# Down weights read once and summed in the tail; ternary quarters in the freed key half; attention weights in four rooms; low parts all on GpSimd

## The chip, the cores and the metric

The kernel runs on the 8 cores of one Trainium2 chip. Every core executes the same program on two of the 16 batch items, reads all weights itself, and talks to no other core. The metric is the device time of the slowest of the eight cores, in microseconds (us). The kernel before takes 290.06 us, the median of three runs (289.53 to 290.88).

## What is computed

One block of three parts, each added to the running rows x of shape (16, 64, 512), with 16 heads of 32. The first part is a cross attention of the 64 rows of an item on 1601 context rows. The second is an attention of the 64 rows on each other, where `x @ wq.T` is reshaped to heads without a transpose, so that a "head" is four rows of one item. The third is a gated network whose weights are rounded to three values (ternary) and whose rows are rounded to 8 bits.

```python
def weight_quant(w):
    scale = 1.0 / clip(mean(abs(w)), 1e-05)          # one number over the whole matrix
    return clip(round(w * scale), -1.0, 1.0) / scale

def bitlinear(x, w):
    return einsum('bsi,oi->bso', act_quant(x), weight_quant(w))

x = x + xattn(layernorm(x), ctx, ctx, mask, ...)     # softmax over 1601 context rows
x = x + attn(layernorm(x), ...)                      # rope at one fixed position: a gain on q and k
x = x + bitlinear(silu(bitlinear(x, w_gate)) * bitlinear(x, w_up), w_down)
```

The mean of |w| needs a whole matrix of 2048 x 512 (4 MB) before one of its entries can be rounded.

## The kernel before, in words

*Fills.* A core's context, 2 x 1601 rows, is projected to keys and values by 58 fills. A fill is one bank of accumulators: the products high x high, low x high (L349, L350) and high x low (L354) of rows and weights that were split into a high and a low part. Its result is copied out on ScalarE (L635, L663) or VectorE.

*Phases.* The heads go in halves, so there are four phases, (item, half). In each the scores of four groups are formed on TensorE (L401), VectorE masks them and takes maxima (L827), ScalarE takes the exponentials (L707), VectorE divides by their sums (L836), TensorE transposes the four probability matrices (`pe_turn`, L416), ScalarE and VectorE copy them out ("lay", L682 and L686), and TensorE multiplies them with the values in a burst of small matmuls (`pe_weigh`, L440). Transpose i of a phase waits until copy i-1 has been laid.

*What sets the order.* The table PHASES (L101 to 124), written by hand, lists these steps phase by phase with the fills between them; each engine walks it and issues its own share, in this order. An instruction stands behind all earlier ones of its engine.

*The three large weights* come in quarters of 1 MB. Each is read twice. The first read goes through a ring of three buffers (`up_in`, `gate_in`) or the key buffer, and ScalarE sums |w| (`act_sum`, L702). "total" and "mean" reduce the sums over partitions (through TensorE) to a scale. The second read brings the quarter back. POOL (GpSimd) multiplies it by the scale and adds a constant that rounds in float32 (`pool_ternary`, L1113). Then either ScalarE subtracts the constant ("round", L748) and VectorE clips (L963), or VectorE does both in two steps (L966, L968). A room is a buffer that quarters share: a load waits until the quarter before it in the room has been rounded. Gate and up are through before the tail. Down's four quarters are read again in the tail.

*Loads.* All loads are issued by SP, in program order: a load whose room is not free holds back every load behind it. The list after the ring is: gate and up quarters, biases, `aw_xo` and `aw_v`, `aw_k`, `aw_q`, `aw_o` (L1179), v's way through memory (L1210, L1215), down's quarters (L1218).

*The tail* starts behind the last burst. TensorE multiplies with `aw_xo` (L486), transposes the normalised rows h, and projects them with the split weights `aw_v`, `aw_k`, `aw_q` (L497), in this order. Their low parts are made by POOL (`aw_v`, `aw_k`; L1254) and VectorE (`aw_q`; L804). v is stored to memory and read back by four loads into the layout v2, which turns rows into keys of a head. Scores (L540), maxima and subtraction (L1029, L1031), exponentials (L766), transposes (L549), p·v (L560), the output projection (L486 with `aw_o`) and the add to x (L915) follow; then 8-bit rounding, gate and up (L588), silu, and down (L604). `pe_warm` (L471) issues matmuls on constants whose results nobody reads.

```python
PHASES = {                                           # L101
    (1, 1): [("scores", 0), ("total", 1), ("down sum", 2), ("fill", 45), ("mean", 1), ("scores", 1), ("fill", 46),
             ("down sum", 3), ("scores", 2), ("fill", 47), ("scores", 3), ("round", 0), ("exp", 0), ("fill", 48), ("exp", 1),
```

## Time and profile before

| | before |
|---|---|
| profiled execution | 291.55 us |
| span of the slowest core (5) in it | 289.5 us |
| spans of the eight cores | 276.1 to 289.5 us |
| TensorE busy on core 5 | 263.4 us (91%) |
| VectorE busy | 169.1 us (58%) |
| ScalarE busy | 143.3 us (49%) |
| GpSimd (POOL) busy | 43.7 us (15%) |
| moved by DMA on core 5 | 43.95 MB |
| chain that ended last | PE 67%, DMA 8%, issue 7%, DVE 7% |

The span is the time from a core's first to its last instruction; the execution's own time holds 2.05 us more. Shares are averages over stages with different limits, and a busy TensorE may run at half of its clock. So the numbers above say that TensorE carries most of the path, and not where it waits; that is read from its timeline, from the idle time ahead of an instruction and from what ended it.

### The profile page before, as it was taken

Reading aid. Unit: us, or ns where it says so; the run is one execution under the profiler, and the core shown is the slowest. Engines: PE = TensorE matmul, PEld = TensorE weight load, DVE = VectorE, ACT = ScalarE, POOL = GpSimd, SP = SyncE. Lnnn points to the kernel's source line nnn. Section 1 sums busy time; section 2 is a strip of 40 time slices with the busy share of each in tenths; the row PEclk is TensorE's granted clock in tenths of the full one; section 3 lists DMA queues with packets and bytes.
Section 4 is the critical chain, followed back from the end, with each engine's and each line's share of the span. In section 5 each row is a group of like instructions: output and inputs, shape, how many; then the busy total and the mean of one; then the engine's idle time right before and its main releaser. Section 6 shows DMA issues by size and latency. Waiting matters only on the chain.

```text
span 289.5 us, 5730 instructions; the slowest of 8 cores (276.1 to 289.5 us)
## 1 busy us (share of the span) xinstructions
PE 263.4 (91%) x2421; PEld 198.4 (69%) x2421; DVE 169.1 (58%) x360; ACT 143.3 (49%) x183; POOL 43.7 (15%) x40
## 2 busy tenths in 40 slices
PE   6898999999999999999999998899935998796895
PEld 2777876987758888777788766688834776472344
DVE  1555767653478543346644573653599447767792
ACT  3556476973315855214799635655022434161741
POOL 1110100000000000000000005200761543365010
PEclk9799999999999999999999999689975999999799
DMA  5999991002050323079950366259476192790001
GB/s 130 291 309 248 371 292 59 0 3 72 2 143 1 94 55 93 2 234 280 297 209 2 104 194 164 121 153 268 161 250 261 59 388 102 172 414 32 2 0 36
DMA packets 14856, 43.95 MB, mean 152 GB/s; under 512 B 3824, under 2 KB 7664, under 8 KB 10864
## 3 DMA queue, kind: packets, MB, share of 16 engines
q1 hardware_dynamic: 14832, 43.60, 47.8%
q8 instruction: 19, 0.31, 0.5%
q14 instruction: 5, 0.04, 0.0%
HBM read 43.07 MB, written 0.52 MB: 151 GB/s over the span
## 4 chain that ended last, share of the span: by engine, by line
PE 67%; DMA 8%; issue 7%; DVE 7%; SPq 4%; ACT 3%; POOL 3%; POOLq 0%; DVEq 0%; ACTq 0%
PE PS L349 16%; PE PS L350 14%; PE PS L354 14%; PE PS L416 8%; DMA wk_raw<-in_xw_k 5%; PE PS L401 5%; PE PS L440 4%; DMA aw_q<-in_aw_q 3%; PE PS L588 3%; SPq L1122 2%; POOL down_in L1113 2%; PE PS L459 1%; PE PS L604 1%; DVE prob L827 1%; ACT prob L707 1%
## 5 line engine op out<-in xcount | busy, mean ns | idle before, releaser
L349 PE MATMUL PS<-wv_hi,c_hi 128*128 128x512 f32 (+1 forms) x104 | 45.0, 433 | 5.1 <-issue 5.1
L349 PE MATMUL PS<-c_hi,wk_hi 128*128 128x512 f32 (+2 forms) x128 | 46.0, 366 | 3.0 <-ACT c_hi L693 2.3
L350 PE MATMUL PS<-c_hi,wk_lo 128*128 128x512 f32 (+2 forms) x128 | 43.8, 348 | 0.0
L350 PE MATMUL PS<-wv_hi,c_lo 128*128 128x512 f32 (+1 forms) x104 | 42.8, 412 | 0.0
L354 PE MATMUL PS<-c_lo,wk_hi 128*128 128x512 f32 (+2 forms) x128 | 34.2, 349 | 0.0
L354 PE MATMUL PS<-wv_lo,c_hi 128*128 128x512 f32 (+1 forms) x104 | 33.9, 408 | 0.0
L827 DVE CUSTOM_DVE_ANT_0 prob<-PS,nmask,nmax 128x402 f32<-128x402 f32 x48 | 27.7, 633 | 10.4 <-PE PS L401 10.2
L1113 POOL TENSOR_SCALAR again<-again,wscale 128x2048 f32<-128x2048 f32 x5 | 11.3, 2272 | 142.9 <-DMA again<-in_w_gate 142.9
L349 PEld LDWEIGHTS PS<-c_hi,wk_hi 128*128 128x128 f32 x128 | 24.7, 193 | 11.9 <-issue 4.2
L349 PEld LDWEIGHTS PS<-wv_hi,c_hi 128*128 128x128 f32 (+1 forms) x104 | 20.2, 194 | 14.8 <-issue 6.6
L635 ACT ACTIVATE v_sb<-PS 128x512 f32<-128x512 f32 (+1 forms) x20 | 11.9, 597 | 35.1 <-PE PS L354 34.9
L416 PE MATMUL PS<-ident,prob 128*128 128x128 f32 (+1 forms) x208 | 25.7, 275 | 2.3 <-DVE prob L836 2.1
L707 ACT ACTIVATE prob<-prob,nmax 128x1608 f32<-128x1608 f32 x16 | 26.1, 1633 | 1.6 <-DVE nmax L827 1.6
L416 PEld LDWEIGHTS PS<-ident,prob 128*128 128x128 f32 (+1 forms) x208 | 23.2, 140 | 5.0 <-DVE prob L836 2.8
L350 PEld LDWEIGHTS PS<-c_hi,wk_lo 128*128 128x128 f32 x128 | 24.8, 194 | 2.2
L354 PEld LDWEIGHTS PS<-c_lo,wk_hi 128*128 128x128 f32 x128 | 22.7, 192 | 2.9
L354 PEld LDWEIGHTS PS<-wv_lo,c_hi 128*128 128x128 f32 (+1 forms) x104 | 20.0, 192 | 5.5
L350 PEld LDWEIGHTS PS<-wv_hi,c_lo 128*128 128x128 f32 (+1 forms) x104 | 20.3, 195 | 4.5
L804 DVE TENSOR_TENSOR c_lo<-c_raw,c_hi 128x1024 fp32r<-128x1024 f32 (+2 forms) x16 | 15.4, 989 | 11.9 <-ACT c_hi L693 11.9
L682 ACT ACTIVATE probT<-PS 128x1024 f32<-128x1024 f32 x16 | 16.4, 1026 | 11.5 <-PE PS L416 11.3
L663 ACT ACTIVATE kT<-PS,bk_col 128x512 f32<-128x512 f32 (+2 forms) x24 | 13.7, 579 | 16.5 <-PE PS L354 16.5
L471 PE MATMUL PS<-ones 128*128 128x512 bf16 x69 | 19.1, 423 | 1.0 <-POOL ones L1226 1.0
(198 smaller groups left out, 381.9 us busy)
## 6 DMA issues: line engine op xcount, KB each, us to landing
c_raw<-in_ctx SPq DMA_DIRECT2D x8, 512.0 KB, 6.6
gate_in<-in_w_gate SPq DMA_DIRECT2D x4, 1024.0 KB, 19.8
...
down_in<-in_w_down SPq DMA_DIRECT2D x4, 1024.0 KB, 10.5
...
```

The costliest lines, as they stand in the source:

```text
L349: pe.matmul(psum, lh, rh, start=(half == 0 and i == 0), stop=False)
L350: pe.matmul(psum, ll, rh, start=False, stop=False)
L354: last = pe.matmul(psum, lh, rl, start=False, stop=(half == 1 and i == n - 1))
L401: mm = pe.matmul(PS[S * h:S * h + S, i, 0:SW], qT[rows, HG * s + h, b, :], kT[rows, HG * s + h, n * SW:(n + 1) * SW], start=True, stop=True)
L416: mm = pe.transpose(PS[0:keys.stop - keys.start, c // 4, c % 4 * P:(c % 4 + 1) * P], prob[s][i][:, keys], ident[:, :])
L471: pe.matmul(PS[:, bank, :].rearrange("p (a n) -> p a n", a=2), halves[:, 0:P], halves.unsqueeze(1).to_broadcast([P, 2, 2 * P]), start=True ...
L663: ins = eng.activation(dst, src, ACT.Identity, bias=bk_col[:, i:i + 1])
L682: ins = eng.activation(dst[:, 0:8, :].rearrange("p c n -> p (c n)"), PS[:, 0:2, :].rearrange("p j n -> p (j n)"), ACT.Copy)
L707: act.activation(prob[s][i][:, 0:S2W], prob[s][i][:, 0:S2W], ACT.Exp, scale=-1.0, bias=nmax[:, i, SB - 1:SB], accum_out=rsum[:, i:i + 1]). ...
L804: dve.tensor_tensor(lo, raw, hi.bitcast(F32), ALU.subtract).then_inc(ready, 1)
L827: dve.tensor_tensor_reduce(prob[s][i][:, keys], PS[:, i, 0:SW], nmask[:, keys], 1.0, nmax[:, i, n - 1:n] if n else BIG, ALU.add, ALU.min, ...
L1113: pool.tensor_scalar(raw, raw, wscale[:, i:i + 1], MAGIC, ALU.mult, ALU.add).then_inc(w_scaled, 1)
```

## The change

It has four parts.

1. *Down is read once.* The four loads of down in the phases go, and so do "down sum" and "mean 2" there. In the tail ScalarE sums the quarters that wait for their rounding (`act_down_sum`; its written output lands in the room of the ternary result and is overwritten later), the mean is formed ahead of p·v (`pe_weight_sum(pe, 2)`, `dve_mean`), and POOL scales after that.
2. *The second read of gate and up.* Its first three quarters follow the up quarters through the ring; ScalarE rounds them in phase (1,0), into the half of the key buffer that no later fill writes, free once the scores of (1,0) are formed. Quarters 3 to 7 go through two rooms, `keys` and `first`. Which engine rounds which quarter is dealt anew in ROUNDED_ON_ACT.
3. *Attention weights.* `aw_k` and `aw_q` get the room of the second context tile and are read ahead of `aw_xo` and `aw_v`; `aw_o` is read behind v's way through memory. Key and query are projected ahead of value. The low part of `aw_q` goes to POOL as well.
4. One `pe_warm` of the tail, ahead of the scores (6 matmuls), is gone, and others write to another bank.

What stands in the table and in the functions of the tail (pieces of the diff):

```diff
-AGAIN_AT = ((0, 1, 0, 1), (2, 3, 0, 1))
 TERNARY = [(i, q) for i in range(3) for q in range(QUARTERS)]
-ROUNDED_ON_ACT = {(0, 0), (1, 1), (1, 3), (2, 1), (2, 3)}
-IN_RING = QUARTERS + 2
+ROOMS = ["ring", "ring", "ring", "keys", "first", "keys", "first", "keys"]
+ROUNDED_ON_ACT = {(0, 0), (0, 1), (0, 2), (0, 3), (1, 0), (2, 2), (2, 3)}
+IN_RING = QUARTERS + 3
...
+    (1, 0): [("scores", 0), ("fill", 34), ("up sum", 0), ("fill", 35), ("scores", 1), ("up sum", 1), ("mean", 0), ("fill", 36),
...
+    (1, 1): [("scores", 0), ("total", 1), ("fill", 45), ("mean", 1), ("scores", 1), ("fill", 46), ("round", 3), ("scores", 2),
...
-            pe_project_split(pe, 4, "v", qkv_done["v2p"])
-            pe_project_split(pe, 6, "k", qkv_done["k2p"])
+            pe_project_split(pe, 4, "k", qkv_done["k2p"])
             for bank, cols in zip(Q_BANKS, D_HALVES):
                 pe_project_split(pe, bank, "q", qkv_done["q2p"], cols)
-
-            pe.wait_ge(v_biased, 1)
-            pe_warm(pe, 6, 4)
...
+            pe_weight_sum(pe, 2)
             pe.wait_ge(v2_loaded, 16 * 2 * B)
             pe.wait_ge(v2_ones, 1)
...
+        def act_down_sum(act, q):
+
+            act.wait_ge(raw_loaded["down"][q], 16)
+            if q >= 2:
+
+                act.wait_ge(wpart_ready, 2 * QUARTERS + q - 1)
+            act.activation(tern(2, q % 2), down_in[q][:, :], ACT.Abs,
+                           accum_out=wpart[:, 2, q:q + 1]).then_inc(wpart_ready, 1)
...
         def act_tail(act):
-            act_aw_high(act, "k", (1, 3))
+            act_high(act, aw_loaded["q"], 16, aw_hi["q"][:, :, :], aw["q"][:, :, :], aw_hi_ready["q"])
             copy_half(act, "act", h_turned, hT_half, hT_ready)
-            act.wait_ge(pv_done, 2 * G)
-            act_high(act, aw_loaded["q"], 16, aw_hi["q"][:, :, :], aw["q"][:, :, :], aw_hi_ready["q"])
             act_sqrt(act, 1)
             act_table(act, 0, ACT.Exp)
+            act.wait_ge(pv_done, 2 * G)
+            for q in range(QUARTERS):
+                act_down_sum(act, q)
...
-            dve_aw_low(dve, "q")
...
+            dve_total(dve, 2)
+            dve_mean(dve, 2)
...
+            for n in range(IN_RING):
+                if n >= RING:
                     sp.wait_ge(wpart_ready, QUARTERS + n - RING + 1)
-                elif n == IN_RING:
-                    sp.wait_ge(qk_done, 16 * (2 * B - 1))
-                elif n > IN_RING:
-                    sp.wait_ge(wpart_ready, QUARTERS + n)
+                i, q = (1, n) if n < QUARTERS else (0, n - QUARTERS)
                 raw, loaded, count = summed(n)
-                i, q = divmod(n, QUARTERS)
-                sp.dma_start(raw, (w_up, w_down)[i][:, q * FF:(q + 1) * FF]).then_inc(loaded, 16)
-
-            def load_again(i, q):
-                if again_before(i, q):
-
-                    e, count = rounded(*again_before(i, q)[-1])
-                    sp.wait_ge(w_rounded[e], count)
-                sp.dma_start(raw_quarter(i, q), (w_gate, w_up)[i][:, q * FF:(q + 1) * FF]).then_inc(
-                    raw_loaded["again"][AGAIN_AT[i][q]], 16)
+                sp.dma_start(raw, (w_gate, w_up)[i][:, q * FF:(q + 1) * FF]).then_inc(loaded, 16)
...
+            def load_raw(n):
+                i, q = TERNARY[n]
+                raw, loaded, count = raw_quarter(i, q)
+                before = [m for m in range(n) if ROOMS[m] == ROOMS[n]]
+                if before:
+
+                    e, rounds = rounded(*TERNARY[before[-1]])
+                    sp.wait_ge(w_rounded[e], rounds)
+                sp.dma_start(raw, (w_gate, w_up)[i][:, q * FF:(q + 1) * FF]).then_inc(loaded, 16)
...
+            sp.wait_ge(filled, AT["k", B - 1, TILES - 1, G - 1] + 1)
+            load_raw(3)
             tile_used(0)
...
+            for n in range(4, 2 * QUARTERS):
+                load_raw(n)
             sp.wait_ge(capped, 16 * 2 * B)
             load_bias("v", ab_v)
             load_bias("q", ab_q)
+            tile_used(1)
+            load_projection("k", aw_k)
+            load_projection("q", aw_q)
             tile_used(2)
             load_projection("xo", xw_o)
             load_projection("v", aw_v)
             tile_used(3)
-            load_projection("k", aw_k)
             load_bias("k", ab_k)
-            load_projection("q", aw_q)
+            load_down(0)
+            load_down(1)
             sp.wait_ge(pv_done, 2 * G)
+            load_down(2)
+            load_down(3)
             load_bias("o", ab_o)
-            load_projection("o", aw_o)
 
             sp.wait_ge(v_biased, 1)
...
-            for q in range(QUARTERS):
-                sp.dma_start(down_in[q][:, :], w_down[:, q * FF:(q + 1) * FF]).then_inc(raw_loaded["down"][q], 16)
+            load_projection("o", aw_o)
...
-            for name in ("v", "k"):
+            for name in ("k", "v", "q"):
```

On ScalarE in phase (1,0), from exponential 1's sum to the copy of transpose 3, before (`prob_i` are the probabilities of group i, `probT_i` their copied transposes, `up_in_155` to `157` the three buffers of the ring, L702 a sum, L663 the copy of a key fill):

```order
L682 ACTIVATE probT_0_139<-PS 128x1024 [waits turned]
L707 ACTIVATE prob_2_133,rsum<-prob_2_133,nmax 128x1608 [waits capped]
L663 ACTIVATE kT<-PS,bk_col 128x512 [waits filled]
L682 ACTIVATE probT_1_140<-PS 128x1024 [waits turned]
L707 ACTIVATE prob_3_134,rsum<-prob_3_134,nmax 128x1608 [waits capped]
L702 ACTIVATE up_in_156,wpart<-up_in_156 128x2048 [waits summed_loaded1]
L663 ACTIVATE kT<-PS,bk_col 128x512 [waits filled]
L682 ACTIVATE probT_2_141<-PS 128x1024 [waits turned]
L702 ACTIVATE up_in_157,wpart<-up_in_157 128x2048 [waits summed_loaded2]
L663 ACTIVATE kT<-PS,bk_col 128x322 [waits filled]
L682 ACTIVATE probT_3_142<-PS 128x1024 [waits turned]
```

and after the change (lines have moved by one; L756 is a rounding, here of the first three gate quarters, written into the key buffer kT):

```order
L681 ACTIVATE probT_0_139<-PS 128x1024 [waits turned]
L706 ACTIVATE prob_2_133,rsum<-prob_2_133,nmax 128x1608 [waits capped]
L662 ACTIVATE kT<-PS,bk_col 128x512 [waits filled]
L756 ACTIVATE kT<-up_in_156 128x2048 [waits w_scaled,qk_done]
L681 ACTIVATE probT_1_140<-PS 128x1024 [waits turned]
L706 ACTIVATE prob_3_134,rsum<-prob_3_134,nmax 128x1608 [waits capped]
L662 ACTIVATE kT<-PS,bk_col 128x512 [waits filled]
L756 ACTIVATE kT<-up_in_157 128x2048 [waits w_scaled]
L681 ACTIVATE probT_2_141<-PS 128x1024 [waits turned]
L662 ACTIVATE kT<-PS,bk_col 128x322 [waits filled]
L681 ACTIVATE probT_3_142<-PS 128x1024 [waits turned]
```

The sums of down quarters 0 and 1 (in `up_in_156` and `up_in_157`), ahead of copies 2 and 3, have gone; two roundings stand ahead of copies 1 and 2.

On VectorE in phase (1,1), from the first division to the copies of transpose 2, before (L963 clips what ScalarE rounded, L966 and L968 round and clip a quarter; L686 and L687 are VectorE's share of laying):

```order
L963 TENSOR_SCALAR tern_gate<-tern_gate 128x2048 [waits w_rounded_act]
L966 TENSOR_SCALAR tern_gate<-kT 128x2048 [waits w_scaled]
L968 TENSOR_SCALAR tern_gate<-tern_gate 128x2048 [waits w_rounded_dve]
L686 COPY probT_1_144<-PS 128x512 [waits turned]
L687 COPY probT_1_144<-PS 65x128
L834 RECIPROCAL rinv<-rsum 128x1 [waits exp_done]
L836 TENSOR_SCALAR prob_3_138<-prob_3_138,rinv 128x1608 [waits rinv_ready]
L966 TENSOR_SCALAR tern_gate<-again_159 128x2048 [waits w_scaled]
L968 TENSOR_SCALAR tern_gate<-tern_gate 128x2048 [waits w_rounded_dve]
L686 COPY probT_2_145<-PS 128x512 [waits turned]
```

and after (L973, L979 and L981 are the same three steps):

```order
L845 TENSOR_SCALAR prob_1_136<-prob_1_136,rinv 128x1608 [waits rinv_ready]
L973 TENSOR_SCALAR kT<-kT 128x2048 [waits w_rounded_act]
L685 COPY probT_0_143<-PS 128x512 [waits turned]
L686 COPY probT_0_143<-PS 65x128
L843 RECIPROCAL rinv<-rsum 128x1 [waits exp_done]
L845 TENSOR_SCALAR prob_2_137<-prob_2_137,rinv 128x1608 [waits rinv_ready]
L979 TENSOR_SCALAR kT<-raw_keys 128x2048 [waits qk_done,w_scaled]
L981 TENSOR_SCALAR kT<-kT 128x2048 [waits w_rounded_dve]
L685 COPY probT_1_144<-PS 128x512 [waits turned]
L686 COPY probT_1_144<-PS 65x128
L843 RECIPROCAL rinv<-rsum 128x1 [waits exp_done]
L845 TENSOR_SCALAR prob_3_138<-prob_3_138,rinv 128x1608 [waits rinv_ready]
L979 TENSOR_SCALAR kT<-raw_first 128x2048 [waits w_scaled]
L981 TENSOR_SCALAR kT<-kT 128x2048 [waits w_rounded_dve]
L685 COPY probT_2_145<-PS 128x512 [waits turned]
```

One clip has moved ahead of copy 0; ahead of copies 1 and 2 a quarter in two steps stands as before, but now of up (`raw_keys` is the room keys, `raw_first` the room first) instead of gate, and the clip ahead of copy 1 is gone.

On ScalarE in the tail, from the query weights' high part to the softmax, after the change (L747 is a sum over a down quarter, L775 the exponential, L778 the copy of the transposed p):

```order
L692 ACTIVATE aw_q_hi<-aw_q 128x2048 [waits aw_loaded_q]
L634 ACTIVATE hT_hi<-PS 128x256 [waits h_turned]
L716 ACTIVATE root_1_80<-root_0_79 128x1 [waits ln_step1]
L712 ACT_TABLE_LOAD
L712 ACTIVATE table_out<-ones 128x1 [waits ones_ready]
L747 ACTIVATE tern_down,wpart<-down_in_167 128x2048 [waits down_loaded0,pv_done]
L747 ACTIVATE tern_down,wpart<-down_in_168 128x2048 [waits down_loaded1]
L747 ACTIVATE tern_down,wpart<-down_in_169 128x2048 [waits wpart_ready,down_loaded2]
L747 ACTIVATE tern_down,wpart<-down_in_170 128x2048 [waits wpart_ready,down_loaded3]
L775 ACTIVATE p_191<-p_191 128x512 [waits shifted2] x2
L778 ACTIVATE pT_192<-PS 128x512 [waits turned2] x2
```

Before, L766 (now L775) followed straight behind the table load; now the four sums stand between, each with a wait for its load.

## Rows read from the trace of the kernel before

**Rows 1.** Spans and mean granted TensorE clock of two of the cores:

```profile
core 5: 289.5 us, clock 0.958
...
core 6: 276.1 us, clock 0.987
```

**Rows 2.** TensorE's timeline, core 5: start, us, engine, line, operation, [idle before <-releaser]:

```profile
158.01 1.61 PE L416 MATMUL PS<-ident,prob 128*128 128x128 f32 x13 [0.19 <-issue]
...
181.86 1.76 PE L416 MATMUL PS<-ident,prob 128*128 128x128 f32 x13 [2.12 <-DVE prob L836]
...
189.74 1.74 PE L416 MATMUL PS<-ident,prob 128*128 128x128 f32 x13
...
194.13 1.58 PE L416 MATMUL PS<-ident,prob 128*128 128x128 f32 x13
...
212.63 2.49 PE L440 MATMUL PS<-probT,v_sb 128*32 128x64 f32 x128 [2.40 <-issue]
...
220.20 0.79 PE L349 MATMUL PS<-wv_hi,c_hi 128*128 128x512 f32 x1 [5.08 <-issue]
...
224.91 0.39 PE L349 MATMUL PS<-wv_hi,c_hi 128*65 128x512 f32 x1
...
236.47 1.20 PE L497 MATMUL PS<-aw_v_hi,hT_hi 128*128 128x512 f32 x4 [0.30 <-ACT hT_hi L635]
...
242.40 0.64 PE L497 MATMUL PS<-aw_q_hi,hT_hi 128*128 128x256 f32 x4
...
253.94 1.43 PE L560 MATMUL PS<-v,pT 64*64 64x33 f32 x64
...
256.74 3.69 PE L486 MATMUL PS<-aw_o,oT 128*128 128x256 f32 x16 [0.16 <-ACT oT L774]
```

**Rows 3.** Busy time by stretch, core 5: stretch, PE, PEld, DVE, ACT, POOL, PEclk, DMA, GB/s:

```profile
184.00:190.00 6.00, 5.98 (x16) 4.71 (x17) 4.33 (x9) 2.32 (x4) 1.82 (x1) 0.50 0.01 1
```

**Rows 4.** ScalarE's timeline, core 5:

```profile
151.89 1.03 ACT L682 ACTIVATE probT<-PS 128x1024 f32<-128x1024 f32 x1 [0.45 <-PE PS L416]
...
156.90 1.02 ACT L682 ACTIVATE probT<-PS 128x1024 f32<-128x1024 f32 x1
...
176.98 1.91 ACT L748 ACTIVATE tern_gate<-again 128x2048 bf16<-128x2048 f32 x1 [3.26 <-PE PS L354]
...
251.34 0.63 ACT L766 ACTIVATE p<-p 128x512 f32<-128x512 f32 x1 [9.37 <-DVE p L1031]
```

**Rows 5.** VectorE's timeline, core 5:

```profile
173.96 0.64 DVE L827 CUSTOM_DVE_ANT_0 prob<-PS,nmask,nmax 128x402 f32<-128x402 f32 x1 [1.55 <-PE PS L401]
...
188.36 1.22 DVE L966 TENSOR_SCALAR tern_gate<-kT 128x2048 bf16<-128x2048 f32 x1
...
206.16 3.02 DVE L966 TENSOR_SCALAR tern_gate<-kT 128x2048 bf16<-128x2048 f32 x1 [8.06 <-POOL kT L1113]
...
263.19 0.41 DVE L915 TENSOR_TENSOR x_res<-PS,x_res 128x256 f32<-128x256 f32 x1
```

**Rows 6.** DMA queues of core 5, 217.0 to 217.5: packets, MB, share of engines:

```profile
q8 instruction: 1, 0.02, 20.1%
```

**Rows 7.** TensorE's timeline, core 6, the same instruction as 220.20 on core 5:

```profile
212.24 0.50 PE L349 MATMUL PS<-wv_hi,c_hi 128*128 128x512 f32 x1 [2.95 <-issue]
```

**Rows 8.** The tile kT as a target of loads, core 5, from 155 on:

```profile
DMA to landing us min/median/max: 5.6/7.5/13.2
```

**Rows 9.** POOL's timeline, core 5:

```profile
206.09 7.32 POOL L1113 TENSOR_SCALAR again<-again,wscale 128x2048 f32<-128x2048 f32 x3
...
227.59 4.97 POOL L1254 TENSOR_TENSOR aw_v_lo<-aw_v,aw_v_hi 128x512 fp32r<-128x512 f32 x4 [9.48 <-ACT aw_v_hi L693]
```

**Rows 10.** The tile v_scratch, core 5: reads with ns of one, and landing times:

```profile
L1215 SPq DMA_DIRECT2D v<-v_scratch x4: 617/620/621, 244.6 to 246.6; - x4
...
DMA to landing us min/median/max: 2.1/3.7/3.9
```

**Rows 11.** The tile down_in, core 5: landing times of its four loads:

```profile
DMA to landing us min/median/max: 7.2/10.5/14.1
```

134 lines of the change are left out of this document (62 added, 72 removed).

## The prediction

> **What bounds the kernel now.** I read the spans of the cores first: core 5 is the slowest at 289.5 us, core 6 runs the same program in 276.1 [rows 1], so some 13 us of the time are waits that only some cores have. The profiled execution took 291.55 us, 2.05 more than its longest span, and lies 1.5 above the median of 290.06; the sum below is made against the span and moved by these two at its end. Next comes TensorE's timeline on core 5, and there the idle times ahead of its instructions [rows 2]. Until the second key phase, (1,0), nothing in the program changes. Behind that, the reader is to see four places. (a) 2.12 us idle ahead of the first transpose of the last softmax phase (181.86); the granted clock behind it is 0.50, the 1.2 GHz level [rows 3], and the next transpose comes 7.9 us later instead of the 4.4 between the following two (189.74 to 194.13). (b) 2.40 us ahead of the burst of small matmuls at 212.63. (c) 5.08 us behind that burst, at 220.20. (d) The tail: from the first attention projection (236.47, called T0) 17.5 us to p·v (253.94), 20.3 to the output projection (256.74), and 26.7 to the add of its result on VectorE (263.19) [rows 2, 5].
>
> Behind (a) stands ScalarE: it waited 3.26 us with the rounding of the first gate quarter (176.98, 1.91 long), and exponential 0 had to stand behind that [rows 4], until 178.9, although its maxima were there at 174.6 (the row at 173.96 [rows 5]). Behind (b) stands VectorE: it idled 8.06 us for a quarter that POOL had to scale (206.16), and the copies that release the burst stand behind that. Place (c) names no releaser; a packet of the instruction queue runs between 217.0 and 217.5 [rows 6], and core 6 stops at the same instruction for 2.95 us [rows 7]. So I read it as instruction fetch behind 256 small instructions in 2 us, made longer where the queues are full of weights.
>
> **The change part by part.**
> *Key phase (1,0).* ScalarE loses down sum 0 ahead of the third copy at 156.90, and gets two roundings there, one of them ahead of the second copy at 151.89, where it idled 0.45 [rows 4]. All three go once over 128 x 2048 floats; I take 1.91 for each, from the rounding at 176.98. The third copy moves to 156.90 + 2 x 1.91 - 1.91 - 0.45 = 158.4 and ends 1.0 later; the fourth transpose waits for it and stood at 158.01 [rows 2]. Cost: +1.4 us. The loads of these quarters stand in SP's queue where the first down loads stood, a phase ahead of their use; were one late, each us would be one of TensorE's.
>
> *Place (a).* With that 1.4, TensorE is ready for transpose 0 at 181.86 - 2.12 + 1.4 = 181.1. ScalarE meets round 3 before exponential 0: its load is issued when the last key fill is through, at 158.01 + 1.4 + 1.6 (transpose) + 1.8 (the fill of the last 322 columns, 322/512 of the 2.8 worked out under (c)), some 162.8, and lands 6.5 later (my value, between the shortest 5.6 and the median 7.5 [rows 8]); POOL scales it in 2.4 (7.32 for three [rows 9]), ScalarE rounds 1.9: 173.6. The maxima come at 174.6 + 1.4 = 176.0, and from exponential 0 to the transpose it is 3.0 (178.9 to 181.86): 179.0, before 181.1. So the 2.12 go, and with them the half clock: transpose 1 comes 4.4 behind transpose 0, at 185.5 instead of 189.74: -4.2 us.
>
> *Ternary steps ahead of VectorE's copies.* Quarters of up now stand ahead of the copies on which transposes 2 and 3 wait. Lower bound 0 (all are there in time). Upper bound 4: VectorE's first step takes 1.22 us alone (188.36) and 3.02 beside POOL's scaling (206.16) [rows 5, 9], 1.8 more, and two such steps stand there, each with a shorter one behind it. I take +1.5, nearer to the lone row, since POOL has one quarter at a time here and not three on end.
> That collision is where the Trainium skill speaks against the change (SBUF — State Buffer, Who interferes with whom): a VectorE operation in a two-port mode and a GpSimd operation lock each other out for a whole instruction. By that rule each pair is hit whenever a scaling runs, and the sum would hold 4 instead of 1.5.
>
> *Place (b).* The copies no longer wait for a late quarter: -2.4. Behind it the burst, 2.49 long, runs at full clock: -0.5 (as a half of its instructions at half clock).
>
> *Place (c).* TensorE's instructions are the same but for one matmul, so the fetch stays, and weights are still landing there. I take core 6's 2.95 for 5.08: -2.1 (bounds 0 and the whole 5.08). The first fill behind the gap took 4.7 us (220.20 to 224.91), where a fill between transposes takes 2.8 (4.4 less a transpose): -1.9 (bound 0).
> The Trainium skill (Runtime: NRT & Kernel Launch, Instruction fetch mechanics) has the crossing of a 16 KiB block of instructions mostly hidden. By that rule the gap would be a wait on data and might go altogether; the sum would be 2.95 lower. That two cores stop at one instruction with no releaser speaks against it.
>
> *To T0:* -4.2 + 1.5 - 2.4 - 0.5 - 2.1 - 1.9 = -9.6, so T0 is 226.9.
>
> *Low parts on POOL.* The last fill starts 11.6 ahead of T0 (224.91) and ends at T0 - 8.8. Value's high part is made beside it, and POOL makes its low part (4.97 [rows 9]) from about T0 - 9.7 to - 4.7; query's high part (1.9, as the roundings, which are as large) follows the last fill's copy, ready at T0 - 6.3, its low part at T0 + 0.3. It is wanted at T0 + 3.8. Cost 0, cover 3.5; past that each us is paid. VectorE is rid of the one that it made.
>
> *Tail, value last.* Value and key took 5.93 us (236.47 to 242.40), so with query, by half of that, value ends at T0 + 8.9 and its bias step, which I take at 0.8, at 9.7. Then the store 2.1, three issue steps of 0.66 and the last read, 3.7 [rows 10]: p·v at T0 + 17.5, as before. TensorE itself is through with the softmax's transposes some 3 us earlier (the cover under the down sums, below), a longer idle than in (a). Output projection: 3.69 at full clock; at half clock by the ratio of (a), 7.9 to 4.4, it is 6.6; I take 5.0. Its weights now stand behind v2's reads in SP's queue: issued at T0 + 14.4, landed 5.6 to 7.2 later, the shortest of [rows 8, 11], at 20.0 to 21.6, while p·v needs 2.8 to reach it (253.94 to 256.74): T0 + 20.3. I take 20.6. Its end is 25.6, the add 25.8, instead of 26.7: -0.9. Before, VectorE waited there for ScalarE's rounding (the projection ended at 256.74 + 3.69 = 260.4, the add came at 263.19); now it makes both of its down quarters itself, two first steps of 1.22, two second ones that I put at half of it, and 2 for collisions, from about T0 + 19.2 to 24.9, just ahead of the add.
>
> *Down sums.* Four of 1.9 and a read-out, 8 us, stand ahead of ScalarE's softmax. ScalarE idled 9.37 there, and p·v came 2.6 behind the softmax's start (251.34 [rows 4]). From about T0 + 3 they end at T0 + 11, and p·v could follow at 13.6: 3.9 us of cover under the wait for v2. Their loads are issued from T0 - 8.8 to T0 - 6; the slowest of four took 14.1 [rows 11], T0 + 8.1, wanted at T0 + 9. POOL scales behind that in 9.8, T0 + 14.3 to 24.1. The 4 MB less to read are worth nothing by themselves; it is the waits they caused that count.
>
> *Behind the add* the 26.3 us are left as they are. Sum: -9.6 - 0.9 = -10.5, span 279.0. Core 6 has little of these waits to lose and comes out near 275. Against the median it is 279.0 + 2.05 - 1.5 = 279.6; the slowest of eight may have one more short wait, so I say 280.
>
> **Rivals.**
> *Nothing waits (17%).* The ternary steps cost 0, the output weights are in time, the clock holds over the wait for v2, no wait is added: 280 - 1.5 - 0.3 - 1.3 - 0.4 (the short wait) = 276.5. For it: core 6 keeps its pace behind 2.95 us. Against: in (a) 2.12 us were enough.
> *Half of the gain (16%).* The fetch stays at 5.08 with the half clock behind it (+2.1 + 1.9), ternary steps 4 (+2.5): 286.5. For it: three weights are in the queue at that burst. Against: core 6 had loads there as well.
> *Slower: the rooms (8%).* Quarters 3 to 7 go through two rooms, each load waiting until the one before is rounded, and the roundings stand in ScalarE's and VectorE's queues ahead of exponentials and copies. If each load takes the longest 13.2 us of [rows 8] instead of 6.5, round 3 ends at 180.3, exponential 0 comes 4 later, and the two steps on VectorE behind that push transposes 2 and 3 and the fill behind the burst by some 9.3 in all; two gaps of over 2 us bring back the half clock of (a), +3.5, and the output weights come 0.9 later: +13.7, 293.7. It decides from some 12 us a load on. For it: 13.2 did occur. Against: the median is 7.5, and the rooms leave two loads in flight at most.
>
> **How the numbers follow.** Forecast (277 to 284) 53%, nothing waits 17%, half of the gain 16%, between that and the rooms 6%, rooms 8%. Half a per cent, 1.5 us, is about what a measurement can tell from no change. Faster 0.86, same 0.06, slower 0.08. The unknown costs' bounds are -1.5 (ternary), -1.3 (clock), -0.3 (weights), -2.95 (fetch) and +2.5, +2.1, +1.9, +1.6, +0.9, not all at once. Reaching into the other cases until two in ten are left out: 273.5 to 289.
>
> **What would show it.** Right: no idle ahead of the last phase's transpose 0 and clock 1.00 behind it; the fourth transpose of (1,0) 1.4 later; a stop of about 3 us behind the burst; T0 near 227 on all cores, whose spans lie closer together than 13 us; p·v released by v2 at T0 + 17; a half clock in the output projection. Wrong: VectorE's copies late by several us at transposes 2 and 3, a softmax that waits for down sums, T0 above 232, or an output projection that waits for its weights by over 2 us.

## The result and the profile after

The median went from 290.47 to 281.31 us, a ratio of 0.968 (interval 0.964 to 0.973): faster by 3.2%. The 290.47 holds a fourth execution before, of 294.23 us, in a slower state of the chip; the ratio goes by the other three, whose median is the 290.06 above. The prediction said 280. The profiled execution took 281.36 us, its slowest core, again core 5, 279.6 [rows 1]:

```profile
core 5: 279.6 us, clock 0.963
core 6: 273.0 us, clock 0.987
```

The spans of the eight cores now lie 6.6 us apart (273.0 to 279.6) where 13.4 stood before; DMA moved 39.77 MB on core 5 instead of 43.95. TensorE was busy for 260.2 us instead of 263.4, so the gain is almost all idle time and half clock, not work.

Where it came from is read by stage. "Start" is the first transpose of phase (1,0), T0 the first attention projection; each stage ends where the next instruction named starts. Means over the eight cores of the profiled execution, in us:

| | start to T0 | T0 to p·v | p·v to output projection | to gate/up | gate/up to end |
|---|---|---|---|---|---|
| before | 85.7 | 16.3 | 2.8 | 11.8 | 19.7 |
| after | 77.3 | 17.6 | 3.9 | 11.1 | 19.2 |

So 8.4 us went ahead of T0, and the tail became 1.2 longer. On core 5, TensorE's timeline after the change (start, us, engine, line, operation, [idle before <-releaser]) answers to [rows 2]:

```profile
161.51 1.61 PE L413 MATMUL PS<-ident,prob 128*128 128x128 f32 x13 [1.36 <-ACT probT L681]
...
183.07 1.58 PE L413 MATMUL PS<-ident,prob 128*128 128x128 f32 x13
...
187.30 1.58 PE L413 MATMUL PS<-ident,prob 128*128 128x128 f32 x13
...
193.26 1.61 PE L413 MATMUL PS<-ident,prob 128*128 128x128 f32 x13 [1.57 <-DVE probT L686]
...
209.33 1.99 PE L437 MATMUL PS<-probT,v_sb 128*32 128x64 f32 x128
...
211.25 0.51 PE L346 MATMUL PS<-wv_hi,c_hi 128*128 128x512 f32 x1
...
217.01 2.67 PE L437 MATMUL PS<-probT,v_sb 128*32 128x64 f32 x176
...
225.25 1.18 PE L494 MATMUL PS<-aw_k_hi,hT_hi 128*128 128x512 f32 x4
```

The reader is to see what is missing: no idle time in brackets at 183.07 (place a), 209.33 (place b) and 211.25 (place c), where 2.12, 2.40 and 5.08 us stood. Two new short waits have come, at 161.51 for ScalarE and at 193.26 for VectorE. The stretch that answers to [rows 3] (columns as there) has the clock at 1.00:

```profile
181.00:187.00 6.00, 6.00 (x34) 5.08 (x33) 5.12 (x6) 6.00 (x7) 2.00 (x2) 1.00 0.26 64
```

The tail of core 5, TensorE's timeline:

```profile
238.70 0.66 PE L546 MATMUL PS<-ident,p 128*128 128x128 f32 x4 [2.67 <-ACT p L775]
...
243.40 1.93 PE L558 MATMUL PS<-v,pT 64*64 64x33 f32 x64 [1.40 <-DMA v<-v_scratch]
...
247.37 4.78 PE L483 MATMUL PS<-aw_o,oT 128*128 128x256 f32 x16
```

and VectorE behind p·v, ahead of and at the add [rows 5]:

```profile
249.86 1.21 DVE L979 TENSOR_SCALAR tern_down<-down_in 128x2048 bf16<-128x2048 f32 x1
251.10 2.27 DVE L981 TENSOR_SCALAR tern_down<-tern_down 128x2048 bf16<-128x2048 bf16 x1
253.29 0.40 DVE L924 TENSOR_TENSOR x_res<-PS,x_res 128x256 f32<-128x256 f32 x1
```

The output projection takes 4.78 us instead of 3.69 (granted clock 0.77 over 247.4 to 252.1, 0.50 from p·v up to it) and ends at 252.15; the add comes 1.1 later, since VectorE still clips a quarter of down.

### The profile page after: what moved, and what is told of

It reads as the page before. It is cut to its first block, busy times and chain, and to the rows that moved or that the text cites. A ratio compares the mean times of both kernels' runs of the same rounds, so it can differ in the third digit from the quotient of the medians.

```text
span 279.6 us, 5721 instructions; the slowest of 8 cores (273.0 to 279.6 us)
## 1 busy us (share of the span) xinstructions
PE 260.2 (93%) x2415; PEld 197.6 (71%) x2415; DVE 164.1 (59%) x357; ACT 146.8 (53%) x185; POOL 51.7 (18%) x44
## 2 busy tenths in 40 slices
DMA packets 14281, 39.77 MB, mean 142 GB/s; under 512 B 3760, under 2 KB 7600, under 8 KB 10800
## 4 chain that ended last, share of the span: by engine, by line
PE 65%; DVE 9%; ACT 8%; DMA 7%; SPq 6%; issue 4%; DVEq 0%
PE PS L346 14%; PE PS L347 12%; PE PS L351 12%; PE PS L413 6%; PE PS L398 5%; DMA wk_raw<-in_xw_k 5%; PE PS L437 4%; PE PS L586 3%; PE PS L494 3%; ACT prob L706 2%; SPq L1144 2%; SPq L1133 2%; DMA v<-v_scratch 1%; PE PS L456 1%; ACT probT L681 1%
## 5 line engine op out<-in xcount | busy, mean ns | idle before, releaser
L346 PE MATMUL PS<-c_hi,wk_hi 128*128 128x512 f32 (+2 forms) x128 | 46.8, 372 | 4.3 <-ACT c_hi L692 2.5
L347 PE MATMUL PS<-c_hi,wk_lo 128*128 128x512 f32 (+2 forms) x128 | 44.4, 353 | 0.0
L346 PE MATMUL PS<-wv_hi,c_hi 128*128 128x512 f32 (+1 forms) x104 | 43.0, 413 | 0.0
L347 PE MATMUL PS<-wv_hi,c_lo 128*128 128x512 f32 (+1 forms) x104 | 41.2, 396 | 0.0
L346 PEld LDWEIGHTS PS<-c_hi,wk_hi 128*128 128x128 f32 x128 | 25.1, 196 | 12.9 <-issue 4.6
L351 PE MATMUL PS<-wv_lo,c_hi 128*128 128x512 f32 (+1 forms) x104 | 32.6, 395 | 0.0
L634 ACT ACTIVATE v_sb<-PS 128x512 f32<-128x512 f32 (+1 forms) x20 | 11.9, 597 | 36.9 <-PE PS L351 36.8
L1124 POOL TENSOR_SCALAR up_in<-up_in,wscale 128x2048 f32<-128x2048 f32 x3 | 6.5, 2168 | 113.2 <-DMA up_in<-in_w_gate 113.2
L346 PEld LDWEIGHTS PS<-wv_hi,c_hi 128*128 128x128 f32 (+1 forms) x104 | 19.1, 184 | 9.3 <-ACT v_sb L634 3.1
L681 ACT ACTIVATE probT<-PS 128x1024 f32<-128x1024 f32 x16 | 16.5, 1029 | 13.4 <-PE PS L413 13.3
L813 DVE TENSOR_TENSOR c_lo<-c_raw,c_hi 128x1024 fp32r<-128x1024 f32 (+2 forms) x16 | 15.5, 989 | 13.4 <-ACT c_hi L692 13.3
L351 PEld LDWEIGHTS PS<-wv_lo,c_hi 128*128 128x128 f32 (+1 forms) x104 | 19.1, 184 | 5.1
L347 PEld LDWEIGHTS PS<-wv_hi,c_lo 128*128 128x128 f32 (+1 forms) x104 | 19.2, 184 | 4.2
L662 ACT ACTIVATE kT<-PS,bk_col 128x512 f32<-128x512 f32 (+2 forms) x24 | 13.7, 581 | 12.9 <-PE PS L351 12.9
L845 DVE TENSOR_SCALAR prob<-prob,rinv 128x1608 f32<-128x1608 f32 x16 | 19.3, 1207 | 0.6
## 6 DMA issues: line engine op xcount, KB each, us to landing
gate_in<-in_w_gate SPq DMA_DIRECT2D x4, 1024.0 KB, 19.7
```

The source lines that it names most:

```text
L346: pe.matmul(psum, lh, rh, start=(half == 0 and i == 0), stop=False)
L347: pe.matmul(psum, ll, rh, start=False, stop=False)
L351: last = pe.matmul(psum, lh, rl, start=False, stop=(half == 1 and i == n - 1))
L634: return eng.activation(dst, src, ACT.Copy)
L662: ins = eng.activation(dst, src, ACT.Identity, bias=bk_col[:, i:i + 1])
L681: ins = eng.activation(dst[:, 0:8, :].rearrange("p c n -> p (c n)"), PS[:, 0:2, :].rearrange("p j n -> p (j n)"), ACT.Copy)
```

## The experiments

I had one theory for each of three places. For (c): a fetch of instructions that is late. For (a) and (b): the order in which round 0 and ternary 3 stand ahead of exponentials and copies. For the tail: down's steps and the way of v through memory. The overall rival was that the order is worth nothing by itself, and the gain is that the quarters of gate and up come earlier once down is not read in the phases.

**E1: is it where the block of instructions ends?** One idle matmul put back, so that TensorE has as many instructions ahead of the burst as before.

```diff
-("turn", 0), ("exp", 2), ("ternary", 5), ("fill", 50)
+("turn", 0), ("exp", 2), ("pad", 1), ("ternary", 5), ("fill", 50)
```

> The kernel after, with one 1-column matmul more on TensorE at the place where the kernel before formed down's mean (behind transpose 0 of the last phase); its result is read by nobody. TensorE's instructions ahead of the second burst are then as many as before. Theory 'fetch' (the stop behind the second burst depends on how the blocks of the instruction stream lie against the burst): on most cores an idle time of 2.5 to 5 us with no releaser is back ahead of the first fill behind the second burst, and second to third burst take 10 to 15 us instead of 7.7; time 284 to 287. Rival 'weights' (the stop came from the weights that were loaded and rounded at that time): no stop, 7.7 us from burst to burst, time 281.3 within 0.8.

Measured: 282.12 us, ratio 0.968 (0.962 to 0.973), and no stop behind the burst on any core. Where the block ends did not make the stop go.

**E2: the same from the other side.** One matmul less in before.

```diff
-WARM = 10
+WARM = 9
```

> The kernel before, with 9 instead of 10 dummy matmuls at its very start, so that all of TensorE's instructions stand one matmul earlier; nothing else changes. Theory 'fetch': the stop behind the second burst goes on all cores, 5.1 us on core 5, and with it the half clock behind it; second to third burst take 7.7 to 10 us; time 290.3 less 3 to 7: 283 to 287. Rival 'weights': the stop stays at 2.7 to 5.1 us on six or seven cores, time 290.3 within 1.

Measured: 290.91 us, ratio 0.997 (0.993 to 1.001). The stop stays on 7 of 8 cores, 2.1 to 4.1 us, but one matmul later in the program, here on core 5 at the second matmul of the fill and not at the first:

```profile
212.94 0.50 PE L350 MATMUL PS<-wv_hi,c_lo 128*128 128x512 f32 x1 [2.21 <-issue]
```

Together: the stop is tied to a count of instructions, as a fetch is; whether it shows is decided by something else. It ends with the packet too: in before, E2, E3, E5, E6 and E9 TensorE went on 2.2 to 3.1 us behind the start of a packet of the instruction queue on every core that stopped without a releaser.

**E3: place (a) alone.** Round 0 behind exponential 1 in before.

```diff
-("scores", 3), ("round", 0), ("exp", 0), ("fill", 48), ("exp", 1),
+("scores", 3), ("exp", 0), ("fill", 48), ("exp", 1), ("round", 0),
```

> The kernel before, with ScalarE's rounding of the first gate quarter moved from ahead of exponential 0 of the last phase to behind exponential 1. Theory 'rounding ahead of the exponential': the idle time ahead of transpose 0 (1.4 to 3.5 us on all cores) falls under 0.5 and transposes 0 and 1 lie 4.2 apart on all cores instead of 5.3 to 7.9; time 290.3 less 2 to 6: 284 to 288. Rival 'late quarter': the quarter is as late as before, VectorE's copies ahead of the bursts pay for it instead, and the time is 290.3 within 1.

Measured: 291.16 us, ratio 1.000 (0.997 to 1.003). The idle time ahead of transpose 0 goes on all cores, T0 comes 1.7 earlier in the mean, and the tail is 1.2 longer. The round that moved makes the ternary step late, and with it copy 1 and transpose 2, as on core 1:

```profile
193.13 1.61 PE L416 MATMUL PS<-ident,prob 128*128 128x128 f32 x13 [2.22 <-DVE probT L687]
...
215.68 0.50 PE L349 MATMUL PS<-wv_hi,c_hi 128*128 128x512 f32 x1 [4.48 <-issue]
```

The gain that I expected was not there; moving a wait is not removing it while the quarter behind it is late.

**E4: value first, output weights earlier.** After, with value projected ahead of key and query, and `aw_o` read ahead of v's store.

```diff
+            pe_project_split(pe, 4, "v", qkv_done["v2p"])
+            pe_project_split(pe, 6, "k", qkv_done["k2p"])
...
+            load_projection("o", aw_o)
             sp.wait_ge(v_biased, 1)
```

> The kernel after, with value projected and biased ahead of key and query as in the kernel before, and the output weights loaded ahead of v's way through memory. Theory 'value last costs': p.v no longer waits for v's reads (1.4 to 3.9 us of idle on all cores) but for the softmax, at some T0 + 15.5 instead of 16.4 to 19.9, and the output projection runs at full clock, 3.7 instead of up to 5; time 281.3 less 2.5 to 4.5: 277 to 279. Rival 'down sums cost': the four sums that end 12.8 us behind T0 hold the softmax, and the output weights make them later still: at most 1 us is won, 280 to 282.

Measured: 284.38 us, ratio 0.973 (0.963 to 0.983). No gain over the change; the cause is read from E7, which has the same edit.

**E7: E4, and one quarter of down less on VectorE ahead of the add** (quarter 1 rounded by ScalarE, and clipped behind the add).

```diff
-(1, 0), (2, 2), (2, 3)}
+(1, 0), (2, 1), (2, 2), (2, 3)}
...
-            for q in range(2):
-                dve_ternary(dve, 2, q)
+            dve_ternary(dve, 2, 0)
```

> As the kernel with value first, and besides ScalarE rounds three of down's quarters instead of two, so that VectorE has two ternary steps ahead of the add instead of four, and the clip of quarter 1 stands behind the 8-bit rows. Theory 'VectorE's steps hold the add' (in the profile after the output projection ended at 252.15 and the add began at 253.29): the add follows the output projection by 0.4 us on all cores; 1 us less than value first alone, 276 to 278. Rival: the clips ahead of the first gated product hold gate and up by as much; no gain over value first alone.

Measured: 281.71 us, ratio 0.969 (0.961 to 0.978). The add follows the projection at once on six cores and 1.4 us behind it on two, and gate and up begin 10.1 behind the projection's start in the mean (after 11.1). But p·v came at T0 + 18.7 in the mean (after 17.6). On core 5 it waits longer for v:

```profile
246.69 1.94 PE L557 MATMUL PS<-v,pT 64*64 64x33 f32 x64 [4.13 <-DMA v<-v_scratch]
```

The tile v_scratch, first after the change and then here:

```profile
DMA to landing us min/median/max: 2.6/3.5/4.0
```

```profile
DMA to landing us min/median/max: 2.5/2.9/10.9
```

The 10.9 is the store of v (2.7 in after; on the eight cores 8.3 to 10.9 against 2.0 to 2.7): it was issued earlier, with down's quarters and `aw_o` still under way ahead of it. What value first gains, the store loses in the queues; E11 tests that.

**E6: do the weights in the queues hold the fetch?** Before, the last up quarter re-read only in 8 of its 2048 columns.

```diff
+                size = 8 if (i, q) == (1, 3) else FF
-(w_gate, w_up)[i][:, q * FF:(q + 1) * FF]
+(w_gate, w_up)[i][:, q * FF:q * FF + size]
```

> The kernel before, which reads only 8 of the 2048 columns of the last up quarter a second time, so that this quarter's values are not the right ones; nothing else changes. Theory 'the fetch queues behind weights' (the packet of the instruction queue waits for the load of that quarter, which is in flight at the second burst): the packet comes before or early in the second burst on all cores, no stop behind it, 7.5 us from first to second and 7.7 to 8.5 from second to third burst on all cores; time 291 less 3 to 6: 285 to 288. Rival 'the block alone': the packet is asked for at the same instruction as ever and stops TensorE for 2 to 3 us; second to third burst 10 to 11 us, 288 to 290.

Measured: 292.23 us, ratio 1.005 (1.001 to 1.008). The stop stays on all eight cores, 2.9 to 4.8 us; core 5:

```profile
214.71 0.50 PE L349 MATMUL PS<-wv_hi,c_hi 128*128 128x512 f32 x1 [3.20 <-issue]
```

Missed. But the edit did not empty the queues, since the loads behind that quarter moved up: ahead of the packet, which starts at 212.3 here, the DMA engines were busy for 0.94 of the time (columns as in [rows 3]):

```profile
209.30:212.30 3.00, 2.21 (x130) 1.83 (x128) 2.97 (x3) 0.56 (x1) 2.41 (x1) 1.00 0.94 377
```

So it shows that this one load does not make the stop, and not that weights have no part in it. In all eight cores of before the packet of the instruction queue ([rows 6] on core 5) comes 3.9 to 4.7 us behind the end of copy 3, the one that burst 2 waits for; here 3.9 to 4.6, in E2 3.7 to 4.4. In E3 the distance is less even, 4.0 to 6.2 on the seven cores that stopped. On core 5 of before, VectorE's row of that copy:

```profile
212.08 0.27 DVE L687 COPY probT<-PS 65x128 f32<-65x128 f32 x1
```

The copy ends at 212.35, the burst starts at 212.63, the packet begins at 217.09, the fill at 220.20. In before and E2 one core each did not stop (core 1, but for 0.3, and core 7): it had the copy done 3.8 and 3.7 us ahead of the burst. So a new theory: TensorE, held by its wait for copy 3, comes too late to where it asks for the next instructions.

**E5: 2 MB more to read.** After, two spare quarters read ahead of `aw_xo`, a single execution.

```diff
+            for i in range(2):
+                sp.dma_start(spare[i], w_down[:, i * FF:(i + 1) * FF]).then_inc(spared, 16)
             tile_used(2)
             load_projection("xo", xw_o)
```

> The kernel after, with two loads of 1 MB more (two down quarters, into a spare place in memory that nobody reads), issued when the last transpose of the last phase is through, ahead of the loads of the output weights of the first attention part. Theory 'the fetch queues behind weights': the packet of the instruction queue that came 0.4 to 3 us ahead of the second burst now comes behind it, and a stop of 2 us or more with no releaser is back ahead of the first fill behind the burst on most cores. Rival 'the block alone': the packet keeps its place ahead of the burst and there is no stop. In both cases the weights that are read behind the two loads are some 5 us later, and T0 may be up to 5 us later.

Measured: 291.1 us, spans 281.3 to 289.3, start to T0 86.3 in the mean: nearly all of the gain is gone. The stop is back on all eight cores, 2.8 to 5.6 us; core 5:

```profile
216.40 0.58 PE L348 MATMUL PS<-wv_hi,c_hi 128*128 128x512 f32 x1 [4.15 <-issue]
```

Copy 3 ended here at 200.3, as in after (200.0), 9.3 ahead of the burst. The packet of the instruction queue, first in after (207.0 to 207.6 us, ahead of the burst), then here (213.3 to 213.9, behind it); packets, MB, share of engines:

```profile
q8 instruction: 1, 0.02, 10.1%
```

```profile
q8 instruction: 1, 0.02, 17.1%
```

So weights in the queues can bring the same stop about with no copy late: there are two ways to it. And 2 MB read at the wrong place cost some 9 us, which no count of bytes over the span would tell.

**E9: copy 3 earlier, place (c) alone.** Before, ternary 3 behind copy 3.

```diff
-("turn", 2), ("ternary", 3), ("fill", 52), ("turn", 3),
+("turn", 2), ("fill", 52), ("turn", 3), ("ternary", 3),
```

> The kernel before, with one step of VectorE moved: the rounding of the last gate quarter stands behind copy 3 of the last phase instead of ahead of it. So far the packet of the instruction queue came 4 to 5 us behind the end of copy 3 in the kernel before and its variants, and the stop was there whenever copy 3 ended less than 3.7 us ahead of the second burst. Theory 'the wait holds the fetch' (the block of instructions behind the burst is only asked for once TensorE's sequencer is past the wait for copy 3 that stands ahead of the burst): copy 3 ends 8 us ahead of the second burst, no wait ahead of it, no stop behind it, 7.7 us from second to third burst on all cores unless late attention weights hold something; time 291 less 4 to 7: 284 to 287. Rival 'weights in the queues hold the fetch': the last up quarter and the attention weights are in flight as before at that time, the packet keeps its time and the stop stays at 2 to 5 us; 288 to 291.

Measured: 290.95 us, ratio 1.000 (0.996 to 1.003). The stop is gone: at most 1.14 on any core. On core 5 VectorE's copy 3 moved from 212.08 to 197.81:

```profile
197.81 0.27 DVE L687 COPY probT<-PS 65x128 f32<-65x128 f32 x1
...
218.01 5.74 DVE L863 TENSOR_SCALAR aw_xo<-aw_xo,wo_mean 128x512 f32<-128x512 f32 x4
```

and TensorE:

```profile
209.99 0.50 PE L349 MATMUL PS<-wv_hi,c_hi 128*128 128x512 f32 x1 [0.60 <-issue]
...
224.09 6.41 PE L486 MATMUL PS<-aw_xo,oT 128*128 128x256 f32 x16 [5.01 <-DVE oT L843]
```

With copy 3 early, 9.3 us ahead of the burst, the stop falls from 2.7 to 5.1 us to 1.14 at most: most of it in before came from the late copy. What is left goes with the queues. On cores 0, 2, 5 and 6 they were full when the packet came, 0.2 to 0.9 behind the start of the burst, and 0.5 to 1.1 of the stop remain; on cores 1, 3, 4 and 7 they were empty, it came 1.7 to 2.8 ahead of the burst, and there is no stop without a releaser. Core 0 ahead of its packet (207.8), then core 1 (209.5), columns as in [rows 3]:

```profile
205.00:207.00 2.00, 2.00 (x10) 1.51 (x9) 1.97 (x2) 0.94 (x1) 2.00 (x1) 1.00 1.00 385
```

```profile
207.00:209.40 2.40, 2.40 (x12) 1.92 (x11) 2.40 (x1) 0.00 (x0) 2.40 (x2) 1.00 0.01 3
```

The time does not move, because what was won is lost ahead of T0. The projection with `aw_xo` waits 5.01 and then takes 6.41 (granted clock 0.57, full clock 3.69). VectorE's step on `aw_xo` ahead of it (218.01) took 5.74, where it took 1.67 on core 5 of before, since POOL now makes a low part beside it:

```profile
217.98 5.48 POOL L1254 TENSOR_TENSOR aw_v_lo<-aw_v,aw_v_hi 128x512 fp32r<-128x512 f32 x4 [6.72 <-ACT aw_v_hi L693]
```

The step took 2.7 to 5.7 on all eight cores here, 2.7 to 4.8 on five cores of before, and 1.7 on all cores after the change, where POOL is not at work beside it.

**E10: E3 and E9 together**: all that the order can give while down is still read in the phases.

> The kernel before with both moves of single steps: the first rounding of ScalarE behind exponential 1, and VectorE's rounding of the last gate quarter behind copy 3; all reads stay, down is read twice. Theory 'order, not bytes' (what the change won ahead of the tail came from the steps that no longer stand ahead of exponential 0 and copy 3): T0 is 2 to 3 us or less behind that of the kernel after, 225 to 228 on all cores; the tail stays that of the kernel before or gets slower by 1 to 2, since T0 comes earlier than the loads of down; time 280 to 284. Rival 'bytes': without the 4 MB less to read T0 stays at 229 or later on most cores and the time at 286 or more.

Measured: 288.52 us, ratio 0.991 (0.988 to 0.995); start to T0 83.2, that is 2.5 of the 8.4 us. Where the rest is, the stretches between transposes (t0 to t3) and bursts (b1 to b3) tell, means over the eight cores in us:

| | start to t3 of (1,0) | to t0 of (1,1) | to t1 | to b1 | to b2 | to b3 | to T0 |
|---|---|---|---|---|---|---|---|
| before | 11.9 | 24.2 | 6.3 | 12.8 | 8.1 | 12.1 | 10.3 |
| after | 13.1 | 21.6 | 4.2 | 14.8 | 7.5 | 7.7 | 8.5 |
| E9 | 11.9 | 23.9 | 5.4 | 12.8 | 7.5 | 8.3 | 15.9 |
| E10 | 11.9 | 21.6 | 4.4 | 14.7 | 7.5 | 8.0 | 15.0 |

Up to the third burst the order alone is as good as the change (68.2 us against 68.9, before 75.4). Behind it 6.5 are lost, to late loads. ScalarE waited 3.1 to 4.8 us for `aw_v` on all eight cores, whose load landed 12.1 to 13.4 us after its issue (7.0 to 10.6 in after) behind the last up quarter and `aw_xo`; the last copy of values stands behind that, and the last burst waits for the copy. On core 1, ScalarE and TensorE:

```profile
222.13 1.91 ACT L693 ACTIVATE aw_v_hi<-aw_v 128x2048 fp32r<-128x2048 f32 x1 [3.79 <-DMA aw_v<-in_aw_v]
```

```profile
224.57 1.00 PE L440 MATMUL PS<-probT,v_sb 65*32 65x64 f32 x32 [4.62 <-ACT v_sb L635]
```

After the change the last of the eight quarters is scaled by 200.0 on core 5, before by 218.1, and the queues are free of quarters when `aw_v` is read:

```profile
196.69 3.30 POOL L1124 TENSOR_SCALAR raw_keys<-raw_keys,wscale 128x2048 f32<-128x2048 f32 x1 [4.91 <-DMA raw_keys<-in_w_up]
```

**E8: the tail, down off VectorE.** E7's edit of down alone, value kept last, five rounds.

> The kernel after, in which ScalarE rounds three of down's quarters instead of two, so that VectorE has two ternary steps ahead of the add of the output projection instead of four, and clips quarter 1 behind the 8-bit rows. Theory 'VectorE's steps beside POOL's scaling hold the add': the add follows the end of the output projection by at most 0.5 us on all cores and gate and up begin 1 us earlier; time 281.3 less 0.7 to 1.7: 279.6 to 280.6. Rival: the output weights that are read last hold the output projection, and VectorE is through in time on the slowest core: 281.3 within 0.5.

Measured: 280.33 us, ratio 0.963 (0.959 to 0.967). The add now waits for the projection and not the other way round (core 5):

```profile
252.50 0.42 DVE L925 TENSOR_TENSOR x_res<-PS,x_res 128x256 f32<-128x256 f32 x1 [2.35 <-PE PS L483]
```

From the output projection to gate/up 9.8 us pass in the mean (after 11.1). This has the lowest median of all; its interval overlaps that of the change, so the runs do not tell the two apart.

**E11: the tail rearranged.** Value first, `aw_o` ahead of v's store, down's quarters 2 and 3 read behind v, their sums and the mean late, quarter 3 rounded and clipped by POOL.

```diff
-                dve_ternary(dve, 2, q)
+            pool.tensor_scalar(tern(2, 3), down_in[3][:, :], -MAGIC, 1.0, ALU.add, ALU.min)
+            pool.tensor_scalar(tern(2, 3), tern(2, 3), -1.0, None, ALU.max)
```

> The kernel after with its tail in another order: value first, then key and query; the loads in the order down 0, down 1, output weights, v's way through memory, down 2, down 3; down's sums 0 and 1 ahead of the softmax and 2 and 3 behind the copies of the attention's result; the mean behind the output projection; quarter 3 rounded wholly by POOL, quarters 0 and 2 by ScalarE and clipped by VectorE, quarter 1 by VectorE behind the 8-bit rows. Theory 'v's way queues behind down's weights' (with value first v's store landed 10.9 us after its issue, in the kernel after 2.0 to 2.7): the store lands in 3 us, p.v runs at T0 + 15 to 16 for the softmax alone, the output projection at full clock at T0 + 18, gate and up 3 us earlier than now; the end comes 3 us earlier less up to 1.5 for the later clips of down: 281.3 less 1.5 to 3.5: 277.8 to 279.8. Rival 'the later mean': POOL's scaling starts 8 us later than now and the down projection waits for its quarters by as much as is won: 281.3 within 0.8.

Measured: 294.82 us, ratio 1.011 (1.007 to 1.015). The first half is as meant: v's store, with two of down's quarters fewer ahead of it, landed in 2.4 to 4.8 us, p·v came at T0 + 15.8, and the output projection 2.8 behind it. Then POOL, VectorE and TensorE on core 4:

```profile
259.82 7.40 POOL L1284 TENSOR_SCALAR tern_down<-down_in 128x2048 bf16<-128x2048 f32 x1
267.31 5.67 POOL L1286 TENSOR_SCALAR tern_down<-tern_down 128x2048 bf16<-128x2048 bf16 x1
```

```profile
260.20 7.56 DVE L978 TENSOR_SCALAR tern_down<-tern_down 128x2048 bf16<-128x2048 bf16 x1
```

```profile
275.38 1.89 PE L596 MATMUL PS<-ident_b,gq 128*128 128x128 bf16 x16 [7.58 <-DVE gq L1110]
```

VectorE's clip, 0.69 alone, lasts until POOL's first step is through (267.22 and 267.76), and all behind it is late by as much; it stands still for the whole of the other's instruction. On all eight cores a clip took 7.4 to 7.6 us here.

**E12: clock for the tail.** E8 and 16 idle matmuls more, around the wait for v.

```diff
-                pe_warm(pe, 4 if half else 5, 4)
+                pe_warm(pe, 4 if half else 12, 4)
...
             pe_weight_sum(pe, 2)
+            pe_warm(pe, 9, 0)
```

> The kernel with three of down's quarters on ScalarE, and 16 dummy matmuls more on TensorE: 7 ahead of the transposes of the softmax (12 instead of 5), where TensorE waits 0.7 to 2.7 us for the exponentials behind the sums, and 9 ahead of p.v, where it waits 2.6 to 5.7 us for v's reads. Theory 'the half clock of the tail is the price of these idle times': p.v takes 1.1 instead of 1.9 us, the two transposes behind it 0.4 instead of 0.6 each and the output projection 3.7 on all cores instead of up to 5.1; the end is 1.0 to 2.0 us earlier, 280.3 less that: 278.3 to 279.3. Rival 'v's reads set the end': p.v still starts when they land and the matmuls that are through faster are followed by steps of VectorE and POOL that are no earlier: 280.3 within 0.7.

Measured: 282.07 us, ratio 0.966 (0.962 to 0.970): no gain over E8. p·v runs in 1.14 us on six cores (in E8 on one, 1.7 to 1.9 on the others), but it starts when v's last read lands, at T0 + 18.7 in the mean (E8 17.7), which is the rival's mechanism. The output projection is no shorter in the mean (4.2, E8 4.1); on cores 0, 1 and 3 it runs at full clock and has waited for its weights, as on core 0:

```profile
249.33 3.72 PE L483 MATMUL PS<-aw_o,oT 128*128 128x256 f32 x16 [1.23 <-DMA aw_o<-in_aw_o]
```

## Why the prediction was near, and where it was wrong

The sign and the size came out, 281.3 against 280, but partly because misses cancelled. On core 5 the forecast was -9.6 to T0 and -0.9 in the tail. Measured from the start of (1,0) it was -13.6 and +1.3, and the start itself lay 2.3 us later in this execution (148.4 against 146.1; the 2.3 stand already ahead of the first scores, at 37.9 against 35.6, long before anything changed, so they are chance). 2.3 - 13.6 + 1.3 = -10.0, and the span moved by -9.9.

- *Phase (1,0), +1.4.* Right: the fourth transpose comes 1.2 later against the start, with 1.36 idle for ScalarE's copy.
- *Place (a), -4.2.* Right: no idle, clock 1.00, and 4.2 us from transpose 0 to transpose 1 where 7.9 stood. With the +1.2 it gave -4.8. E3 shows that putting exponential 0 ahead is enough for this place, and worth nothing until the quarters are earlier.
- *Ternary steps, +1.5.* Right in the sum: from transpose 1 to the first burst 14.5 us instead of 12.9. VectorE and POOL on core 5:

```profile
188.71 1.22 DVE L979 TENSOR_SCALAR kT<-raw_keys 128x2048 bf16<-128x2048 f32 x1
189.97 2.36 DVE L981 TENSOR_SCALAR kT<-kT 128x2048 bf16<-128x2048 bf16 x1
```

```profile
189.40 2.38 POOL L1124 TENSOR_SCALAR raw_first<-raw_first,wscale 128x2048 f32<-128x2048 f32 x1 [4.61 <-DMA raw_first<-in_w_up]
```

Of four steps one collided, 2.36 instead of 0.69. By the rule of the Trainium skill (SBUF — State Buffer, Who interferes with whom) the sum would have held 4. The rule itself is borne out by E11, with a clip of 7.56 us beside a POOL step of 7.40; what failed is only the reading that a scaling runs whenever VectorE does. That 1.5 fits so well is luck of this core: the stretch grew by about 3.0 on cores 0, 3, 4 and 7, by 0.4 to 0.5 on cores 1 and 6, and by 2.0 in the mean.
- *Place (b), -2.4.* Right on this core: 7.5 from the first to the second burst, 10.0 before. Five cores had nothing to win there, and the mean gain is 0.6.
- *Place (c), -4.0, with the -0.5 of the burst: the step that was mis-sized.* Measured -7.5 (from burst 2 to burst 3, 15.2 to 7.7). I took core 6's 2.95 to be the fetch and the rest to be full queues, "so the fetch stays". The stop went on all cores. In before it was for the most part copy 3 that let TensorE on too late (E9), and for a smaller part the full queues (0.5 to 1.1 us left in E9); the change took both away, as on six of its cores the queues were empty ahead of the packet. The prediction had removed the first cause under (b), by making the copies early, without carrying it to (c). The rule of the Trainium skill that it set aside (Runtime: NRT & Kernel Launch, Instruction fetch mechanics), a crossing of a block mostly hidden, came nearer to the outcome at this place: the sum by it was 2.95 lower. But the gap was not the wait on data that the prediction drew from that rule: E1 and E2 tie it to the count of instructions. Before and E5 show the limits of "mostly", with stops of 2.7 to 5.6.
- *From the third burst to T0.* The sum had no term for it. On core 5 it was -0.4, in the mean -1.8, as VectorE's step on `aw_xo` no longer meets POOL's low parts (E9).
- *T0 near 227.* 225.25; with the start as before it would have been 223. The cores lie closer together, as said.
- *Tail, -0.9: wrong, +1.3.* Three terms failed. The down sums were to be covered, ending at T0 + 11. Two of their loads were late (16.0 from issue to landing at the most, 14.1 before [rows 11]), they ended at T0 + 12.9, and the softmax's transposes waited 2.67, a sign of being wrong that the prediction had named. That alone cost little, since p·v still waited 1.40 for v; it came at T0 + 18.2 (17.5 forecast). From p·v to the output projection 4.0 us passed where 2.8 were taken as before: the granted clock was 0.50 there, and the sum priced half clock in the projection only. So the projection came at T0 + 22.1 (20.6). And VectorE's four steps for down were to be through just ahead of the add: they took 7.4 us instead of 5.7, two clips colliding with POOL (2.35 and 2.27), and held the add until T0 + 28.0 (25.8 forecast). E8 shows this last term: with two steps less the stage behind the output projection is 1.3 shorter in the mean.
- *Half clock in the output projection.* Right: 4.78, where 5.0 was taken, at half clock for a part of it (0.77 granted). *Behind the add* 26.3, as said.
- *"The 4 MB less to read are worth nothing by themselves; it is the waits they caused that count."* The second half is what E5 and E10 bear out: 2 MB put back cost the whole gain ahead of T0 through waits, and with both reads of down in place the order alone gave 2.5 of 8.4 us, as what it won was lost to the load of `aw_v`. Whether that needs fewer bytes, or only an earlier place of this load in SP's list, was not tested.
